# Last layer's attention: scores by query and again by key with four heads in the array's row groups, in place of a stacked copy through DRAM and transposed probabilities

## The chip, the cores and the metric

The kernel runs on the 8 NeuronCores of one Trainium2 chip. Two cores share one of the 4 sequences; they do the recurrent layers twice over and split the rows of the last layer between them, 256 queries each. The metric is the device time of the slowest core in microseconds (us), the median of several executions. Engine names: PE is TensorE (its weight loads stand apart as PEld), DVE is VectorE, ACT is ScalarE, POOL is GpSimd, SP is SyncE, which here only issues DMAs.

## The reference

Four layers run one after the other: an attention layer, two recurrent layers and a last attention layer with an MLP. Only the last one is touched. Its queries come from the 512 rows that layer 2 leaves; its keys and values from the 512 context rows and those 512 rows, 1024 in all, in 16 heads of 32 channels (`x` is the context here, `latents` the result of layer 2):

```python
        residual = latents
        h = jnp.concatenate([x, latents], axis=1)
        q = (latents @ q_w + q_b).reshape(b, k_len, NH, DH)
        kv = (h @ kv_w + kv_b).reshape(b, p + k_len, NH, DH, 2)
        kmat, v = (kv[..., 0], kv[..., 1])
        attn = jnp.einsum('bkhd,bnhd->bhkn', q, kmat) / DH
...
        attn = jnp.where(full_mask[:, None, None, :], attn, -jnp.inf)
        attn = jax.nn.softmax(attn.astype(jnp.float32), axis=-1).astype(q.dtype)
        attn_out = jnp.einsum('bhkn,bnhd->bkhd', attn, v).reshape(b, k_len, H)
        attn_out = attn_out @ out_w + out_b + residual
        out = rmsnorm(attn_out, postnorm_w)
        out = jax.nn.gelu(out @ mlp_w1 + mlp_b1) @ mlp_w2 + mlp_b2
        return out + residual
```

## The kernel before

All of it is `layer3` (line 1492), which starts behind a barrier of all engines at the end of the recurrent layers (line 1489). Constants: `P` = 128 partitions, `L` = 512, `LQ` = 256 queries of this core, `QT` = 2 tiles of 128 queries, `PH` = 16 heads of `PD` = 32 channels, `NK` = 1024 keys in `KT` = 8 tiles, `KP` = 4 pairs of key tiles, `CT` = 4 tiles of 128 channels (four heads each), PSUM in 8 banks of 512 fp32 columns. The context's keys and values, without biases, were made during the recurrent layers and stand in `of_context`.

Each engine runs its own list in order, held back by semaphores alone.

1. **Projections.** PE transposes the rows (L1684) and the core's queries `xq` (L1690), which DVE first has to pick out (L1827, L1829) with `l_half`, loaded by a DMA. `project` (L1677) then makes new keys and queries, L1700 the values. DVE adds the biases into `qf` (L1859, L1861), ACT rounds it to fp32r (L1962), POOL subtracts for the low part (L2029), and SP stores both parts to DRAM (L1645). The two `parts` buffers come free when the store has landed.
2. **Stack.** For each head SP fetches 96 rows of high and low parts, in four DMAs, into one of `SR` = 3 slots of `stack` (`fetch`, L1633). A slot is fetched anew only when both score tiles of the head that had it are made.
3. **Heads.** In steps, per head and query tile: two fp32r matmuls of 96 rows make 128 x 1024 scores (L1733), DVE adds the mask and takes the row's maximum in one instruction (L1891), ACT makes the exponentials and their sum (L1975). PE transposes the 128 x 128 pieces (L1720), ACT (L1968) and DVE (L1873) copy them out, PE multiplies them with the values, four in the array's column groups side by side (`mix`, L1746), DVE takes the four partial sums (L1899) and PE folds them (L1761). Once per four heads the reciprocals of the sums are spread (L1754, L1982) and applied (L1904) into `oT`.
4. **Tail.** Output weights (L1779), norm, MLP (L1796, L1807 to L1809) and the store of `out`. PE waits there for all of `oT`.

Of the kernel before, what the change touches and what calls it, by code (L numbers as in the profile page):

```python
# [4 lines left out]
F32 = mybir.dt.float32  # L5
# [12 lines left out]
LAG0, LAG3 = 3, 2  # L18
# [23 lines left out]
MT = MLP // P  # L42

# [13 lines left out]
class Chip:  # L57


    def __init__(self, nc, top):  # L60
# [19 lines left out]
        self.q3_parts = nc.dram_tensor("q3_parts", (2, C, LQ), F32, kind="Internal").ap()  # L80
        self.k3_parts = nc.dram_tensor("k3_parts", (2, C, NK), F32, kind="Internal").ap()
# [1409 lines left out]

def layer3(chip, t, of_context, ring):
# [3 lines left out]
    with ExitStack() as ctx:  # L1496
# [7 lines left out]
        vec = sb("l3_vec", [P, 3 * CT + MT])  # L1504
        bv = sb("l3_bv", [P, C])
# [6 lines left out]

        def values(s):
            return of_context[:, 2, s, :] if s < LT else vl[:, s - LT, :]

        mi = sb("l3_mi", [P, L], I32)
        fold = sb("l3_fold", [P, PD])
        parts = sb("l3_parts", [P, 2, 2, L], F32R)
        mb = sb("l3_mb", [P, NK])
        SR = 3  # L1520
        stack = sb("l3_stack", [P, SR, LQ + NK])

        TURNED3 = 8
        nmax = sb("l3_nmax", [P, QT * PH])
        den = sb("l3_den", [P, QT * PH])
        rden = sb("l3_rden", [P, QT * PH])
        rdx = sb("l3_rdx", [P, QT, P])
        rdT = sb("l3_rdT", [P, LQ])
        oT = sb("l3_oT", [P, CT, LQ])

        att = chip.rows[:, 0:QT, :]

# [3 lines left out]
        rms = sb("l3_rms", [P, QT])  # L1536

        with ExitStack() as attention:
            def own(name, shape):
                return attention.enter_context(nc.sbuf_tensor(name, shape, F32))  # L1540

            qT = own("l3_qT", [P, CT, LQ])
            part = own("l3_part", [P, 4, LQ])
            qf = own("l3_qf", [P, 2, L])
            vl = own("l3_v", [P, KT - LT, C])
            pr = own("l3_p", [P, 2 * QT, NK])
            pT = own("l3_pT", [P, TURNED3, 2 * LQ])
            nz = own("l3_nz", [P, 2, NK])
# [8 lines left out]
            "vec_loaded", "bv_loaded", "biases_loaded", "wo_loaded", *(f"m1_loaded{k}" for k in range(CT)), "h1_rounded", "h1_split", "m2_rounded", "m2_split", "consts_ready", "keymask_loaded",   # L1557
            "parts_stored0", "parts_stored1", "stacked0", "stacked1", "stacked2", *(f"m2_loaded{i}" for i in range(M2S)), "out_stored",
            "latent_mm", "proj_mm", "v_mm", "scores_mm", "turn_mm", "mix_mm", "spread_mm", "wo_mm", "fold_mm", "part_taken", "an_mm", "m1_mm", "m2_mm",
            "mb_ready", "qf_ready", "v_ready", "at_ready", "z_ready", "pT_dve", "rden_ready", "rdx_ready", "oT_ready",  # L1560
            "at_summed", "an_ready", "nT_ready", "res_ready", "out_ready", "dve_step", "half_loaded", "xq_ready",
            "latent_ready", "high_ready", "low_ready", "p_ready", "pT_act", "rdT_done", "squared", "meansq_ready", "rms_ready", "h1_ready")), "l3_")

        NS = PH * QT
        KP = KT // 2
        NT = PH * KP
        TURN0 = KP + 1

        def mix_step(m):

            return TURN0 + 2 * m + 1 + LAG3

        def fold_step(c):
            return mix_step(8 * c + 7) + 2


        takes_turn = ["pT_dve" if k % 2 and not (k // KP % 4 == 3 and k % KP == 1) else "pT_act" for k in range(NT)]
        taken = [takes_turn[:k + 1].count(takes_turn[k]) for k in range(NT)]

        def taken_by(signal, k):  # L1580

            return takes_turn[:k + 1].count(signal)

        mix_at = {mix_step(m): m for m in range(2 * PH)}
        fold_at = {fold_step(c): c for c in range(CT)}
        STEPS = fold_step(CT - 1) + 1
        takes = sorted([(k + TURN0, 0, ("turn", k)) for k in range(NT)]
                       + [(fold_step(c), 1 + i, (what, c)) for c in range(CT) for i, what in enumerate(("norm", "fold"))]
                       + [(STEPS + lt, 0, ("out", lt)) for lt in range(QT)])
        place = {what: at for at, (_, _, what) in enumerate(takes)}  # L1590
        emptied = [("rdT_done", i + 1) if what == "norm" else ("oT_ready", i + 1) if what == "fold"
                   else ("at_summed", i + 1) if what == "out" else (takes_turn[i], taken[i]) for _, _, (what, i) in takes]

# [7 lines left out]
        def ring_bank(what):  # L1601
            return bank[4 + place[what] % 3]


        PROJ = [(m, half) for m in range(CT) for half in (0, 1, None)]
        NP = len(PROJ)

        FIRST_FETCHES = (4, 6, 8)

        def width(i):  # L1610
            return LQ if PROJ[i][1] is None else L

        def projected(i):
            m, half = PROJ[i]
            if half is None:
                return chip.q3_parts[:, m * P:(m + 1) * P, :]
            return chip.k3_parts[:, m * P:(m + 1) * P, half * L:(half + 1) * L]

        def fetch(h):

            m, i = h // 4, h % SR
            if h >= SR:
                sp_.wait_ge(sem["scores_mm"], (h - SR + 1) * QT)
            if h % 4 == 0:
                for n in range(3 * m, 3 * m + 3):
                    sp_.wait_ge(sem[f"parts_stored{n % 2}"], 16 * (n // 2 + 1))
            d = slice(h * PD, (h + 1) * PD)
            q, k = stack[:, i, 0:LQ], stack[:, i, LQ:]
            for dst, src in ((k[0:PD, :], chip.k3_parts[0, d, :]),
                             (k[PD:3 * PD, :], chip.k3_parts[:, d, :]),  # L1630
                             (q[0:2 * PD, :], chip.q3_parts[:, d, :]),
                             (q[2 * PD:3 * PD, :], chip.q3_parts[1, d, :])):
                sp_.dma_start(dst, src).then_inc(sem[f"stacked{i}"], 16)  # L1633

        def high(i):

            return 1 if PROJ[i][1] is None else 0

        def sp():
            sp_.dma_start(half_pick[:, :], t["half"].partition_broadcast(P)).then_inc(sem["half_loaded"], 16)  # L1640
            sp_.dma_start(bv[:, :], t["l3_bv"].partition_broadcast(P)).then_inc(sem["bv_loaded"], 16)
            for i in range(NP):
                sp_.wait_ge(sem["high_ready"], i + 1)
                sp_.wait_ge(sem["low_ready"], i + 1)
                sp_.dma_start(projected(i).rearrange("n p l -> p n l"),  # L1645
                              parts[:, i % 2, :, 0:width(i)].bitcast(F32)).then_inc(sem[f"parts_stored{i % 2}"], 16)

                if i in FIRST_FETCHES:
                    fetch(FIRST_FETCHES.index(i))
            for h in range(SR, PH):  # L1650
                fetch(h)
                if h == SR:
                    sp_.dma_start(wo[:, :, :], t["l3_wo"]).then_inc(sem["wo_loaded"], 16)
                elif h - SR - 1 in range(CT):
                    k = h - SR - 1
                    sp_.dma_start(m1[:, k, :], t["l3_m1"][:, k, :]).then_inc(sem[f"m1_loaded{k}"], 16)

            sp_.wait_ge(sem["oT_ready"], CT)
            for q in range(MT // 2):
                if q >= M2S:  # L1660
                    sp_.wait_ge(sem["m2_split"], q - M2S + 1)
                sp_.dma_start(m2s[:, q % M2S, :, :], t["l3_m2"][q]).then_inc(sem[f"m2_loaded{q % M2S}"], 16)
            sp_.wait_ge(sem["out_ready"], QT)
            sp_.dma_start(t["out"], att[:, :, :]).then_inc(sem["out_stored"], 16)
            sp_.wait_ge(sem["out_stored"], 16)

        def pe():
            def project(i):
                m, half = PROJ[i]
                if i >= 8:  # L1670
                    pe_.wait_ge(sem["qf_ready"], i - 7)
                for k in range(CT):
                    if half is None:
                        w, x = wq, qT[:, k, :]
                    else:
                        w, x = wk, hT[:, k, :]
                    mm = pe_.matmul(bank[i % 8][:, 0:width(i)], w[:, k, m * P:(m + 1) * P], x,  # L1677
                                    start=k == 0, stop=k == CT - 1)
                mm.then_inc(sem["proj_mm"], 1)


            for c in range(CT):
                for m in range(LT):
# [10 lines left out]
            for i in range(NP):  # L1694
                if PROJ[i][1] != 0:
                    project(i)
# [501 lines left out]
```

## Time and profile before

| | us |
|---|---|
| median of 3 executions | 979.58 |
| the executions | 978.7, 979.58, 1048.63 |
| profiled execution, its own time | 981.53 |
| its span (slowest core, core 5) | 979.9 |
| spans of the other cores | 970.5 to 977.0 |
| busy in the span: PE, DVE, ACT, POOL | 827.5, 636.9, 361.9, 303.3 |

The profile is of one execution on its slowest core, times counted from the first instruction. Matmuls are pipelined and their ends are modelled. A matmul of plain fp32 operands stands as two records, one of fp32r operands or a transpose as one. The granted clock is TensorE's: 1.00 is 2.4 GHz, 0.50 is 1.2 GHz, and what lies between is a mean over a stretch.

### The profile page before, as it was taken

Reading aid. Unit: us, or ns where it says so; the run is one execution under the profiler, and the core shown is the slowest. Engines: PE = TensorE matmul, PEld = TensorE weight load, DVE = VectorE, ACT = ScalarE, POOL = GpSimd, SP = SyncE. Lnnn points to the kernel's source line nnn. Section 1 sums busy time; section 2 is a strip of 40 time slices with the busy share of each in tenths; the row PEclk is TensorE's granted clock in tenths of the full one; section 3 lists DMA queues with packets and bytes.
Section 4 is the critical chain, followed back from the end, with each engine's and each line's share of the span. In section 5 each row is a group of like instructions: output and inputs, shape, how many; then the busy total and the mean of one; then the engine's idle time right before and its main releaser. Section 6 shows DMA issues by size and latency. Waiting matters only on the chain. (4 is left out here: it accounts for less than half of the span.)

```text
span 979.9 us, 12709 instructions; the slowest of 8 cores (970.5 to 979.9 us)
## 1 busy us (share of the span) xinstructions
PE 827.5 (84%) x4480; PEld 511.5 (52%) x4480; DVE 636.9 (65%) x1144; ACT 361.9 (37%) x841; POOL 303.3 (31%) x283
## 2 busy tenths in 40 slices
PE   4888998944999899978999799889979766778897
PEld 1455555413774576546765467553545243444586
DVE  2488988653599788887977889993314153466332
ACT  1398988601224042231412214122122053345342
POOL 0012000033466574557645566553113100000000
PEclk9889999986899799987999789979998886798999
DMA  6454000016032012510224002303133444211130
GB/s 197 95 127 138 1 1 2 1 25 234 1 129 71 17 62 88 185 50 1 87 68 168 23 1 87 116 24 119 62 133 134 147 140 155 88 67 45 65 107 23
DMA packets 21551, 80.44 MB, mean 82 GB/s; under 512 B 3472, under 2 KB 8336, under 8 KB 14736
## 3 DMA queue, kind: packets, MB, share of 16 engines
q1 hardware_dynamic: 20480, 75.68, 23.6%
q10 hardware_dynamic: 1008, 3.95, 1.3%
q8 instruction: 36, 0.59, 0.3%
q14 instruction: 27, 0.22, 0.1%
HBM read 71.88 MB, written 7.73 MB: 81 GB/s over the span
## 5 line engine op out<-in xcount | busy, mean ns | idle before, releaser
L1388 POOL TENSOR_TENSOR rw_S<-rw_S,rw_recept 128x512 f32<-128x512 f32 x128 | 150.9, 1195 | 113.1 <-DVE rw_S L1061 92.7
L1061 DVE TENSOR_TENSOR_SCAN rw_S<-rw_decay,rw_s,psum 128x256 f32<-128x256 f32 x256 | 171.3, 728 | 2.8 <-ACT rw_decay L1331 1.4
L949 PE MATMUL psum<-rw_xm,weights 128*128 128x256 f32 x640 | 157.1, 394 | 7.1 <-DVE rw_xm L1151 7.1
L949 PEld LDWEIGHTS psum<-rw_xm,weights 128*128 128x128 f32 x640 | 119.0, 193 | 36.6 <-issue 12.9
L455 ACT ACTIVATE l_p<-l_nz,l_nmax 128x512 f32<-128x512 f32 x128 | 91.3, 715 | 28.5 <-DVE l_nmax L400 28.1
L273 PE MATMUL psum<-ident,l_p 128*128 128x128 f32 x512 | 83.0, 287 | 13.4 <-ACT l_pT L447 12.1
L273 PEld LDWEIGHTS psum<-ident,l_p 128*128 128x128 f32 x512 | 62.4, 146 | 52.5 <-ACT l_pT L447 30.8
L400 DVE CUSTOM_DVE_ANT_0 l_nz<-psum,l_mask 128x512 f32<-128x512 f32 x128 | 83.0, 684 | 5.2 <-PE psum L282 4.7
L1041 DVE TENSOR_TENSOR psum<-psum,rw_key 128x1024 f32<-128x1024 f32 x64 | 77.7, 1214 | 10.0 <-PE psum L851 9.9
L1891 DVE CUSTOM_DVE_ANT_0 l_nz<-psum,l_mb 128x1024 f32<-128x1024 f32 x32 | 39.0, 1221 | 41.0 <-PE psum L1733 39.6
L1975 ACT ACTIVATE l_p<-l_nz,l_nmax 128x1024 f32<-128x1024 f32 x32 | 36.8, 1149 | 60.4 <-DVE l_nmax L1891 60.4
L1142 DVE SCALAR_TENSOR_TENSOR rw_xm<-psum,rw_vec,rw_sx 128x256 f32<-128x256 f32 x80 | 33.0, 476 | 38.2 <-PE psum L967 38.1
L282 PE MATMUL psum<-l_ks,l_qs 96*128 96x512 bf16 x128 | 51.1, 402 | 4.5 <-DMA l_qs<-q_parts 4.1
L1733 PE MATMUL psum<-l_stack 96*128 96x512 f32 x64 | 27.5, 520 | 32.1 <-DMA l_stack<-q_parts 30.3
L380 DVE COPY l_pT<-psum 128x512 f32<-128x512 f32 x64 | 44.1, 689 | 14.1 <-PE psum L273 14.1
L1442 POOL TENSOR_TENSOR rw_xm<-rw_xm,rw_xa 128x512 f32<-128x512 f32 x40 | 46.2, 1177 | 18.9 <-DVE rw_xm L1142 18.8
L851 PEld LDWEIGHTS psum<-rw_value_parts,pick 32*128 32x128 f32 x512 | 35.7, 188 | 28.6 <-issue 20.0
L851 PE MATMUL psum<-rw_value_parts,pick 32*128 32x256 f32 x512 | 48.9, 308 | 2.1 <-DVE rw_S L1061 2.1
L1720 PE MATMUL psum<-ident,l_p 128*128 128x128 f32 x256 | 43.6, 319 | 3.0 <-ACT l_p L1975 2.4
L1720 PEld LDWEIGHTS psum<-ident,l_p 128*128 128x128 f32 x256 | 33.4, 163 | 21.7 <-issue 12.8
L2036 POOL TENSOR_TENSOR l_rms<-l_meansq,exponent 128x1 f32<-128x1 f32 x2 | 1.1, 558 | 134.2 <-ACT l_meansq L1996 134.2
L865 PE MATMUL psum<-rw_S,places 128*32 128x256 f32 x512 | 37.5, 414 | 0.0
(215 smaller groups left out, 1368.5 us busy)
## 6 DMA issues: line engine op xcount, KB each, us to landing
weights<-in_rw_w SPq DMA_DIRECT2D x32, 1024.0 KB, 5.0
k_parts<-l_parts SPq DMA_DIRECT2D x8, 512.0 KB, 5.4
l_stack<-k_parts SPq DMA_DIRECT2D x16, 256.0 KB
l_m<-in_l_m SPq DMA_DIRECT2D x4, 1024.0 KB, 13.9
l_m<-in_l_m SPq DMA_DIRECT2D x8, 512.0 KB, 3.8
weights<-in_l_wk SPq DMA_DIRECT2D x2, 1024.0 KB, 7.8
weights<-in_l_wv SPq DMA_DIRECT2D x2, 1024.0 KB, 5.1
l_stack<-k_parts SPq DMA_DIRECT2D x16, 128.0 KB
```

The lines of the kernel that those rows point to most:

```text
L273: mm = pe_.transpose(ps[:, lt * P:(lt + 1) * P], pr[:, n % (3 * LT), s * P:(s + 1) * P], ident[:, :])
L282: pe_.matmul(bank[n % 3], qs[:, head(h), lt * P:(lt + 1) * P], ks[:, head(h) // HEADS_K, :], start=True, stop=True).then_inc(sem["scores_m ...
L380: dve_.tensor_copy(pT[:, k % TURNED, :], bank[3 + place[("turn", k)] % 3]).then_inc(sem["pT_dve"], 1)
L400: dve_.tensor_tensor_reduce(out=nz[:, n % 3, :], in0=bank[n % 3], in1=mask[:, n % LT, :], scale=-1.0, scalar=3.0e38, op0=ALU.add, op1=ALU. ...
L455: act_.activation(pr[:, n % (3 * LT), :], nz[:, n % 3, :], ACT.Exp, scale=-1.0, bias=nmax[:, n:n + 1], accum_out=den[:, n:n + 1]).then_inc ...
L851: mm = pe_.matmul(bank[qn % 2 * 2 + b][:, i * LC:(i + 1) * LC], pick[rows, jj // 4, :], value_parts[rows, duo % 2, part, g % 2 * LC:(g % 2 ...
L949: mm = pe_.matmul(ps[:, part * LC:(part + 1) * LC], weight[:, k, m * P:(m + 1) * P], x[:, k, :], start=k == 0, stop=k == CT - 1)
L1041: dve_.tensor_tensor(quad, quad, key[item % 2][:, g, :].unsqueeze(1).broadcast_to([P, 4, LC]), ALU.mult).then_inc(sem["kv_ready"], 1)
L1061: mm = dve_.tensor_tensor_scan(S[:, (4 * qn + i) % SLOTS, 1:LC + 1], decay[item % 2][:, g, :], bank[qn % 2 * 2 + b][:, half * LC:(half + 1 ...
L1388: pool_.tensor_tensor(x, x, recept[item % 2][:, g, :].unsqueeze(1).broadcast_to([P, 2, LC]), ALU.mult).then_inc(sem["rS_ready"], 1)
L1442: pool_.tensor_tensor(x, x, xa[:, 2 * u:2 * u + 2, 1:LC + 1], ALU.add).then_inc(sem["mix_ready"], 1)
L1720: mm = pe_.transpose(ps[:, (i * QT + lt) * P:(i * QT + lt + 1) * P], pr[:, (h * QT + lt) % (2 * QT), s * P:(s + 1) * P], ident[:, :])
```

## The change

The last layer's attention is written anew; the tail and everything ahead of the layer stay.

- Scores are made **twice**. First by query (step `a`): for each head, query tile and half of the keys one fp32 matmul of 32 rows, 128 x 512, and one DVE instruction that adds the mask and keeps the row's maximum alone (64 tiles). Then by key (step `b`): for each pair of key tiles and each of four heads, 128 keys x 256 queries, with the mask and the maximum (split in two fp32r parts) added by a second matmul of 3 rows. ACT's exponential reads PSUM and writes the probabilities already turned (`pT`), which step `pv` multiplies with the values.
- Four heads of a channel tile stand at partitions 0, 32, 64, 96, so each score matmul takes one row group of the array. Operands are plain fp32; there is no `stack`, no parts, no store and fetch, no transposes of probabilities, no folds.
- The sums over keys come from POOL adding the first three pairs (`sum`, 128 x 2048) and matmuls with ones (`den`); DVE takes the reciprocal and multiplies (`norm`), ACT adds the values' bias.
- All PSUM tiles but those of `b` (banks 0 to 3) and of `pv` and `den` (bank 7) go round a ring of banks 4 to 6: a tile waits until the one three before it is taken.
- SP loads the output weights and the four parts of the first MLP matrix at once, in five DMAs of 1 MB.
- The order on each engine comes from a table of offsets, sorted.

```diff
-LAG0, LAG3 = 3, 2
+LAG0 = 3
+LATENT_AT = {"lat": (-344.42, 58.08), "take_lat": -136.1, "qt": (-112.28, 23.79), "take_qt": -83.89, "ck": 5.89,
...
+PERIOD = 22.0
+TILES_A = 4 * QT * 2
...
+    def before(self, tile):
+
+        n = self.index[tile] - 3
...
+        return ("tile_act" if engine == "ACT" else "tile_dve"), self(engine, kind, *self.tiles[n][1:])
...
-            for h in range(SR, PH):
-                fetch(h)
...
+            sp_.dma_start(wo[:, :, :], t["l3_wo"]).then_inc(sem["wo_loaded"], 16)
+            for k in range(CT):
+                sp_.dma_start(m1[:, k, :], t["l3_m1"][:, k, :]).then_inc(sem[f"m1_loaded{k}"], 16)
...
+            def scores(e):
+                ps, (_, g, n) = free_tile(e), e
+                lt, half, r = n // 8, n // 4 % 2, n % 4
+                rows = slice(PD * r, PD * r + PD)
...
+                pe_.matmul(ps, qT[rows, g, lt * P:(lt + 1) * P], keys, start=True, stop=True).then_inc(sem["tile_mm"], 1)
...
+            def keys_scores(g, kp):
...
+                for i in range(2):
+                    s = 2 * kp + i
+                    cols = slice(i * LQ, (i + 1) * LQ)
+                    for r in range(4):
+                        rows = slice(PD * r, PD * r + PD)
+                        if i == 0 and (g or kp):
+                            pe_.wait_ge(sem["exp_ready"], n_exp(g, kp, r) - 4)
...
+                        pe_.matmul(bank[r][:, cols], keys, qT[rows, g, :], start=True, stop=False)
+                    for r in range(4):
+                        rows = slice(PD * r, PD * r + 3)
+                        mm = pe_.matmul(bank[r][:, cols], key_rows[rows, s * P:(s + 1) * P], top_rows[rows, g % 2, :],
+                                        start=False, stop=True)
...
+            def mix(g, kp):
+                pe_.wait_ge(sem["exp_ready"], n_exp(g, kp, 3))
...
+                        mm = pe_.matmul(bank[7][PD * r:PD * r + PD, 0:LQ], values(s)[:, g * P + PD * r:g * P + PD * r + PD],
+                                        pT[:, (KP * g + kp) % 3, r, i * LQ:(i + 1) * LQ], start=s == 0, stop=s == KT - 1)
...
+            def denominators(g):
+                pe_.wait_ge(sem["sum_ready"], at("POOL", "sum", g, 1))
...
+                            mm = pe_.matmul(bank[7][PD * r:PD * r + PD, LQ:2 * LQ], ones[:, :], source[:, r, i * LQ:(i + 1) * LQ],
...
+            def maximum(g, n):
...
+                dve_.tensor_tensor_reduce(
+                    out=scratch[:, n % 2, :], in0=tile(("a", g, n)), in1=mb[:, half * L:(half + 1) * L], scale=-1.0, scalar=3.0e38,
+                    op0=ALU.add, op1=ALU.min, accum_out=halves_top[:, g, lt, half, r:r + 1]).then_inc(sem["tile_dve"], 1)
...
+            def normalised(g):
...
+                chain.step(dve_.reciprocal(rd[:, :], bank[7][:, LQ:2 * LQ]))
+                chain.settle()
+                dve_.tensor_tensor(scaled[:, g % 2, :], bank[7][:, 0:LQ], rd[:, :], ALU.mult).then_inc(sem["norm_ready"], 1)
...
+                act_.activation(pT[:, n % 3, r, :], bank[r], ACT.Exp).then_inc(sem["exp_ready"], 1)
...
+                pool_.tensor_tensor(p_sum[:, :, :], first, second, ALU.add).then_inc(sem["sum_ready"], 1)
```

On PE, in the middle of the heads, the kernel before goes round transposes of probabilities (`l_p`), scores from the stacked parts (`l_stack`) and a product with the values, and at the end of four heads the spread of the reciprocals (`l_rdx`) and the fold:

```order
L1720 MATMUL psum<-ident,l_p 128x128 x8
L1733 MATMUL psum<-l_stack 128x512 x2
L1746 MATMUL psum<-l_pT,of_context 32x256 x4
L1754 MATMUL psum<-ident,l_rdx 128x128 x2
L1761 MATMUL psum<-l_part,l_fold 32x256 x4
```

In the same place the changed kernel has one pair of key tiles between two products with values: `a` (L1724, for the next four heads), `b` (L1745 and its 3 rows in L1748), `den` (L1772) and `pv` (L1762).

```order
L1724 MATMUL psum<-l_kT,l_qT 128x512 x2
L1745 MATMUL psum<-l_qT,of_context 128x256 x4
L1748 MATMUL psum<-l_top_rows,l_key_rows 128x256 x4
L1745 MATMUL psum<-l_qT,of_context 128x256 x4
L1748 MATMUL psum<-l_top_rows,l_key_rows 128x256 x4
L1724 MATMUL psum<-of_context,l_qT 128x512 x3
L1772 MATMUL psum<-l_p_sum,l_ones 32x256 x8
L1772 MATMUL psum<-l_pT,l_ones 32x256 x8
L1724 MATMUL psum<-of_context,l_qT 128x512
```

The transposes and the stacked scores are gone from PE; its list now changes between matmuls of 128, of 32 and of 3 rows and of 32 columns, 55 changes of the array's shape in the whole attention.

At the end of the attention, PE's list of the changed kernel, for the last four heads, where no `a` is left (L1801 is the output weights):

```order
L1762 MATMUL psum<-l_pT,of_context 32x256 x8
L1745 MATMUL psum<-l_qT,l_kT 128x256 x4
L1748 MATMUL psum<-l_top_rows,l_key_rows 128x256 x4
L1745 MATMUL psum<-l_qT,l_kT 128x256 x4
L1748 MATMUL psum<-l_top_rows,l_key_rows 128x256 x4
L1762 MATMUL psum<-l_pT,of_context 32x256 x8
L1762 MATMUL psum<-l_pT,l_v 32x256 x16
L1772 MATMUL psum<-l_p_sum,l_ones 32x256 x8
L1772 MATMUL psum<-l_pT,l_ones 32x256 x8
L1801 MATMUL psum<-weights,l_oT 128x512 x8
```

There `den` waits for POOL's second addition, and DVE's and ACT's last steps follow it.

## Rows read from the trace of the kernel before

**Rows 1.** Busy time by stage of core 5 (windows in us, count in brackets).
```profile
core 5: us, PE busy (x) PEld busy (x) DVE busy (x) ACT busy (x) POOL busy (x), PEclk, DMA share, GB/s
728.40:912.70 184.30, 137.06 (x744) 77.13 (x744) 83.97 (x148) 70.09 (x123) 13.04 (x12) 0.83 0.32 106
912.70:979.90 67.20, 59.33 (x248) 47.31 (x248) 22.13 (x36) 23.09 (x47) 1.12 (x2) 0.95 0.22 71
...
924.70:975.00 50.30, 50.26 (x225) 42.42 (x223) 17.38 (x28) 21.24 (x41) 0.00 (x0) 0.99 0.18 53
```
**Rows 2.** Chain that ended last, 728.4 to 912.7 us: two of the pieces.
```profile
by line: DMA l_stack<-q_parts 29.5%; SPq L1633 19.8%; DMA k_parts<-l_parts 7.8%; PE psum L1720 5.9%; DMA q_parts<-l_parts 5.2%; issue 4.4%; PE psum L1677 4.4%; PE psum L1733 3.8%; PE psum L1746 2.8%; POOL l_parts L2029 2.2%; DMA l_half<-in_
...
757.49 9.51 DMA q_parts<-l_parts
...
794.07 15.96 DMA l_stack<-q_parts
```
**Rows 3.** Waits, 784 to 912.7 us: who for whom, total, times, longest.
```profile
ACT l_p L1975 <- DVE l_nmax L1891: 60.4, 30, 7.0
DVE l_nz L1891 <- PE psum L1733: 39.6, 18, 6.5
...
PE psum L1733 <- DMA l_stack<-q_parts: 30.3, 12, 6.0
```
**Rows 4.** Timeline of PE at the first projections (start, us, records).
```profile
734.05 1.41 PE L1690 MATMUL psum<-ident,l_xq 128*128 128x128 f32 x8 [3.60 <-DVE l_xq L1829]
736.14 6.35 PE L1677 MATMUL psum<-of_context,weights 128*128 128x512 f32 x8 [0.69 <-ACT l_qT L1954]
742.33 1.89 PE L1677 MATMUL psum<-l_qT,weights 128*128 128x256 f32 x8
744.05 3.60 PE L1677 MATMUL psum<-of_context,weights 128*128 128x512 f32 x8
```
**Rows 5.** Chain in the tail: products of 256 and 512 columns.
```profile
938.42 3.45 PE psum L1796 x16
941.88 0.23 PE psum L1807
```
**Rows 6.** Timeline of PE in a recurrent layer: three row groups of 32.
```profile
329.34 1.10 PE L967 MATMUL psum<-rw_tm,rw_w 32*128 32x256 f32 x10 [0.79 <-DVE rw_xm L1142]
...
330.10 0.38 PE L967 MATMUL psum<-rw_tm,rw_w 32*128 32x256 f32 x2
```
**Rows 7.** Chain at the attention's end.
```profile
907.72 0.57 PE psum L1746 x8
...
910.83 0.64 PE psum L1754 x4
...
912.22 0.44 DVE l_oT L1904
```
**Rows 8.** Groups by line and form: busy, mean ns of one, idle before.
```profile
L400 DVE CUSTOM_DVE_ANT_0 l_nz<-psum,l_mask 128x512 f32<-128x512 f32 x128 | 83.0, 684 | 5.2 <-PE psum L282 4.7 <-ACT l_p L455 0.5
...
L1968 ACT ACTIVATE l_pT<-psum 128x512 f32<-128x512 f32 x36 | 20.6, 581 | 3.2 <-PE psum L1720 3.2
...
L1982 ACT ACTIVATE l_rdT<-psum 128x256 f32<-128x256 f32 x4 | 1.5, 368 | 2.0 <-PE psum L1754 2.0
...
L1388 POOL TENSOR_TENSOR rw_S<-rw_S,rw_recept 128x512 f32<-128x512 f32 x128 | 150.9, 1195 | 113.1 <-DVE rw_S L1061 92.7 <-ACT rw_S L1212 11.4 <-ACT rw_recept L1305 9.1
...
L1084 DVE RECIPROCAL rw_rstd<-rw_rstd 128x32 f32<-128x32 f32 x8 | 2.7, 332 | 6.0 <-ACT rw_rstd L1250 6.0
...
L1880 DVE RECIPROCAL l_rden<-l_den 128x8 f32<-128x8 f32 x4 | 0.8, 193 | 0.0
```
**Rows 9.** DMA issues: KB each, median us from issue to landing.
```profile
l_m<-in_l_m SPq DMA_DIRECT2D x4, 1024.0 KB, 13.9
...
l_mi<-in_keymask ACTq DMA_DIRECT2D x1, 256.0 KB, 4.9
...
l_half<-in_half SPq DMA_DIRECT2D x1, 1.0 KB, 3.4
```

More of the change, by code:

```diff
@@ L1489, in rwkv @@
         nc.all_engine_barrier()
+LATENT_AT = {"lat": (-344.42, 58.08), "take_lat": -136.1, "qt": (-112.28, 23.79), "take_qt": -83.89, "ck": 5.89,
+             "k": -76.47, "take_k": -69.0, "q": -44.94, "take_q": -14.28, "v": (-8.04, -2.32, 7.61, 18.36),
+             "take_v": 3.74, "a": (-13.4, 1.02), "max": -15.01, "top": -10.68, "x": 9.61, "row": 13.37,
+             "b": (11.54, 4.43), "exp": (2.28, 0.44), "pv": 11.76, "sum": 22.14, "den": 41.34, "norm": 26.34,
+             "bias": 83.01}
@@ new lines, in latent_timeline @@
+def latent_timeline():
+    return [(engine, e) for _, _, engine, e in sorted((key, n, engine, e) for n, (key, engine, e) in enumerate(latent_plan()))]
+LATENT_SIGNALS = {
+    ("PE", "lat"): "tile_mm", ("PE", "qt"): "tile_mm", ("PE", "k"): "tile_mm", ("PE", "q"): "tile_mm", ("PE", "v"): "tile_mm",
+    ("PE", "a"): "tile_mm", ("PE", "x"): "tile_mm", ("PE", "pv"): "pv_mm", ("PE", "den"): "den_mm",
+    ("ACT", "take_lat"): "tile_act", ("ACT", "take_qt"): "tile_act", ("ACT", "take_k"): "tile_act", ("ACT", "take_v"): "tile_act",
+    ("ACT", "row"): "tile_act", ("ACT", "exp"): "exp_ready", ("ACT", "bias"): "oT_ready",
+    ("DVE", "take_q"): "tile_dve", ("DVE", "max"): "tile_dve", ("DVE", "top"): "top_ready", ("DVE", "ck"): "ck_ready",
+    ("DVE", "norm"): "norm_ready", ("POOL", "sum"): "sum_ready",
+}
@@ L1573, in fold_step @@
[L1573 to L1592, printed above, removed]
+            "vec_loaded", "biases_loaded", "wo_loaded", *(f"m1_loaded{k}" for k in range(CT)), "keymask_loaded", "half_loaded",
@@ L1595, in layer3, with tile, n_exp @@
+        takers = [("ACT", "take_lat", c) for c in range(CT)]
+        def tile(e):
+            return bank[4 + at.index[e] % 3]
+        def n_exp(g, kp, r):
+            return 4 * (KP * g + kp) + r + 1
         M2_LAG = 4
@@ L1619, in fetch @@
[L1619 to L1633, printed above, removed]
@@ L1667, in pe @@
         def pe():
[L1668 to L1679, printed above, removed]
@@ L1682, in pe, with free_tile @@
[L1682 to L1687 removed]
+            def free_tile(e):
+                before = at.before(e)
+                if before:
+                    pe_.wait_ge(sem[before[0]], before[1])
+                return tile(e)
@@ L1737, in mix @@
-            def mix(m):
-                h, half = divmod(m, 2)
-                if half == 0 and h:
-                    pe_.wait_ge(sem["part_taken"], h)
-                last = h * KP + 2 * half + 1
-                for signal in ("pT_act", "pT_dve"):
-                    pe_.wait_ge(sem[signal], taken_by(signal, last))
-                for q in range(4):
-                    k, i = h * KP + 2 * half + q // 2, q % 2
-                    mm = pe_.matmul(bank[7][32 * q:32 * q + 32, 0:LQ], values(4 * half + q)[:, h * PD:(h + 1) * PD],
-                                    pT[:, k % TURNED3, i * LQ:(i + 1) * LQ], start=half == 0, stop=half == 1)
-                mm.then_inc(sem["mix_mm"], 1)
@@ new lines, in pe @@
+            pe_.wait_ge(sem["consts_ready"], 3)
+            for engine, e in events:
+                if engine != "PE":
+                    continue
+                if e[0] == "lat":
+                    latents(e)
+                elif e[0] == "qt":
+                    queries(e)
+                elif e[0] in ("k", "q", "v"):
+                    project(e)
+                elif e[0] == "a":
+                    scores(e)
+                elif e[0] == "x":
+                    spread_tops(e)
+                elif e[0] == "b":
+                    keys_scores(*e[1:])
+                elif e[0] == "pv":
+                    mix(*e[1:])
+                elif e[0] == "den":
+                    denominators(e[1])
@@ new lines, in normalised @@
+            def normalised(g):
+                dve_.wait_ge(sem["den_mm"], at("PE", "den", g))
+                if g >= 2:
+                    dve_.wait_ge(sem["oT_ready"], at("ACT", "bias", g - 2))
+                chain.step(dve_.reciprocal(rd[:, :], bank[7][:, LQ:2 * LQ]))
+                chain.settle()
+                dve_.tensor_tensor(scaled[:, g % 2, :], bank[7][:, 0:LQ], rd[:, :], ALU.mult).then_inc(sem["norm_ready"], 1)
+            for engine, e in events:
+                if engine != "DVE":
+                    continue
+                if e[0] == "ck":
+                    context_bias(e[1])
+                elif e[0] == "take_q":
+                    take_queries(e[1])
+                elif e[0] == "max":
+                    maximum(*e[1:])
+                elif e[0] == "top":
+                    tops_of(e[1])
+                elif e[0] == "norm":
+                    normalised(e[1])
@@ L1917, in dve @@
+            dve_.wait_ge(sem["biases_loaded"], 2 * 16)
+            for m in range(QT):
+                dve_.tensor_tensor(att[:, m, :], xq[:, m, :], bo[:, :], ALU.add).then_inc(sem["at_ready"], 1)
             dve_.wait_ge(sem["at_ready"], QT)
@@ new lines, in add_bias @@
+            def add_bias(g):
+                act_.wait_ge(sem["norm_ready"], at("DVE", "norm", g))
+                act_.activation(oT[:, g, :], scaled[:, g % 2, :], ACT.Identity,
+                                bias=vec[:, 3 * CT + MT + g:3 * CT + MT + g + 1]).then_inc(sem["oT_ready"], 1)
+            for engine, e in events:
+                if engine != "ACT":
+                    continue
+                if e[0] == "take_lat":
+                    take_latents(e[1])
+                elif e[0] == "take_qt":
+                    take_queries(e[1])
+                elif e[0] == "take_k":
+                    take_keys(e[1])
+                elif e[0] == "take_v":
+                    take_values(e[1])
+                elif e[0] == "row":
+                    row(e[1])
+                elif e[0] == "exp":
+                    exponent(*e[1:])
+                elif e[0] == "bias":
+                    add_bias(e[1])
```

498 lines of the change are left out of this document (230 added, 268 removed).

## The prediction

> **What bounds the kernel now.** I read the stages first. From the barrier to the output weights the last attention takes 184.3 us of the span [rows 1], with PE occupied for 137.1, DVE for 84.0 and ACT for 70.1: no engine is full. Then the chain of waits of that stretch: its largest share, 29.5%, is fetches into the stack, 19.8% SP issuing them, 13% stores to DRAM, single pieces of 9.5 and 16.0 us, while the matmuls it names are near a sixth together [rows 2]. Then who waits: ACT 60.4 us for DVE's maxima, DVE 39.6 us for scores, PE 30.3 us for the stack [rows 3]; one chain of idle engines with the fetches at its head. The stage is bound by the trip through DRAM. PE's granted clock is a mean of 0.83 there, against 0.99 in the MLP, where PE hardly pauses [rows 1].
>
> **What goes.** The stores, the fetches, 256 transposes, the copies of turned probabilities, the folds. None of it is replaced by DMA on the path. What is late next must be read from the engines' own loads, so I sum each.
>
> **DVE, ACT, POOL in the new stage.** DVE: 64 tiles of `a` at 0.684 [rows 8] are 43.8 us; 8 instructions of biases at about 0.44 [rows 7], 16 tiny ones at about 0.19 [rows 8], and four `norm`. A `norm` is a reciprocal of 256 columns: 0.193 us for 8 and 0.332 for 32 columns [rows 8] make 0.0058 per column, so 1.6 us, and a product of 0.44 as the old one took [rows 7]. Together 59 us. ACT: 64 exponentials and 14 copies of 128 x 512 at 0.58, eight smaller instructions at 0.37 [rows 8], two more us for key rows and table: 50 us. POOL: 8 additions of 2048 columns, four times 1.195 [rows 8], 38 us. All are far under 184.3 and under PE's sum, which follows. None is counted but where PE waits for it.
>
> **PE, the new bound.** Its first projection can start at 735.5, when the transposes of `xq` end (734.05 + 1.41); before, it waited for their copy until 736.1 [rows 4]. From there, at the full clock:
>
> - A plain fp32 product of 256 columns costs 0.43: eight of them, 16 records, take 3.45 [rows 5]. One of 512 columns costs 0.86. Keys and values are 32 of the latter, 27.6; queries 16 of the former, 6.9. Sum 34.5 us.
> - `b`: 16 pairs of key tiles, each with two sets of four matmuls in four row groups, plain fp32, and two sets of four fp32r ones with 3 rows. Do the groups run side by side? In the recurrent layers six plain fp32 matmuls of 32 rows and 256 columns, two for each of three row groups, 12 records, run from 329.34 to 330.48, 1.14 us [rows 6]; one after the other they would need 6 x 0.43 = 2.6, side by side 0.86 and an end. So a set costs 0.43, a set of 3 rows half of the 0.23 of a 512-column fp32r product [rows 5], 0.115. A pair is 1.09 us, 16 of them 17.4.
> - `pv` and `den`: 48 sets of four in column groups at 0.43: 20.6. The old `mix` was this set and took 0.57 with the change of shape around it [rows 7]; the 0.14 between is my price of a change. 55 changes cost 7.7 us.
> - The spread of the maxima: four times 0.64, as the old spread [rows 7], 2.6.
> - `a`: 64 matmuls, 0.86 each, in row groups. The trace has none of this kind in a ring of three banks. Three side by side would cost 0.29 each, 18.6 together, if DVE always kept up. Alone, 0.86 each, 55. In between stands DVE, which frees a bank each 0.684 us while PE waits or does other work. I take that nearest row: 43.8 us.
>
> What packing leaves is PSUM's emptying. The Trainium skill (TensorEngine Tiling, PSUM Bottleneck) says that row groups speed the array and not the copy out, which may then bind. By it `a` costs 0.684 each, as I chose; by the array's rows alone, 0.29, and the sum would be 25 us lower.
>
> The sum is 34.5 + 17.4 + 20.6 + 7.7 + 2.6 + 43.8 = 126.6, so 862.1.
>
> The skill's measured gain for four row groups (TensorE: Matmul & The Clock Gate, Measured speedup vs the span model) is 3.07, not 4: by that, as an estimate, `b` would cost 5 us more. The three groups in rows 6 show no such loss, and the measurement decides.
>
> **The end.** The last `den` waits for POOL's second addition: two of 4.8 us follow one another from the second pair's exponentials, beside about 8 us of exponentials (two pairs at 2.3) and products; I count 2 us of wait. Then reciprocal 1.6, product 0.44, ACT's bias 0.37, hand-overs 0.3: 4.7 in all, so 866.8.
>
> **The clock.** After PE's pause for `xq` the first four projections took 6.35 us at the lower level, 3.60 later at the higher one [rows 4]: 2.8 us that stay. PE will be occupied nearly throughout, as in the MLP, but waits short times for DVE in the first `a`, so I add 1.4 us for some pieces at 1.2 GHz. With 1.0 for `l_half`, next, that is 5.2, and PE reaches the output weights at 872.0, against 912.7.
>
> **What is moved.** SP's old list held 83 DMAs ahead of the tail, 64 of them fetches; now it issues `l_half` and then 5 MB of weights at once. `l_half` landed after 3.4 us [rows 9] and all of `xq` hangs on it; the 1 MB loads behind it may cost it 0 to 2 us, and I count 1.0. The weights, 13.9 us to landing [rows 9], are not asked for until 872. The mask (4.9 us) is asked for at about 748, by the first maximum. DVE's residual sum, once early, stands behind the last `norm`; two instructions lie beside the output product. The tail itself, 67.2 us [rows 1], is unchanged.
>
> So the stage shortens by 912.7 - 872.0 = 40.7. Against the profiled execution's 981.53 that gives 940.8; the median of the runs is 1.95 lower, so I predict **939**. The price of `a` alone moves it from 914 to 950, the clock from 935 to 961.
>
> **Rivals.**
>
> 1. *PE does not wait for DVE at all.* `a` hides behind `b` and `pv`, 0.29 each: 25 us less, 914. For it: DVE's 59 us fit twice into PE's time. Against: PE's list has up to three or four `a` in a row, and a ring of three banks stops it at the fourth.
> 2. *The clock stays as low as now.* At the 0.83 of rows 1 the 126.6 become 152.5, 25.9 more instead of the 4.2 counted: 961. At 0.75, 977. For it: row and column groups with short waits between; behind PE's pause for `xq` the clock was at the lower level [rows 4]. Against: PE pauses for microseconds now and will for tenths.
> 3. *Row groups run one after the other, and it gets slower.* Then a pair of `b` costs 8 x 0.43 + 8 x 0.115 = 4.36 instead of 1.09, 52 us more, and `a` 55 instead of 43.8: 939 + 64 = 1003. It decides from a pair of 3.6 us on, where the 40.7 are used up. For it: four groups, and 3-row matmuls, stand nowhere in the trace. Against: rows 6, three groups of the same form.
> **How the numbers follow.** A measurement of this kernel tells about 2% from no change, 19.6 us: faster is under 960, slower over 999. My forecast gets 0.64 (its own range 928 to 952), rival 1 0.13, rival 2 0.17, rival 3 0.06. Faster: 0.64 + 0.13 + half of rival 2, 0.08, make 0.85; within 2%: the rest of rival 2, 0.09; slower: 0.06. The range reaches halfway into rivals 1 and 2: 917 to 966.
>
> **What would show it.** In the changed profile: PE at the output weights near 872; a pair of `b` starting and ending within 1.1 to 1.5 us with its four heads starting within hundredths of one another; mean spacing of `a` near 0.7; DVE and ACT occupied for under 65 us each in the stage; a granted clock over 0.9. It is wrong if the four heads start 0.4 us apart, if PE's idle time before `a` and `b` exceeds 15 us, or if the granted clock stays near 0.8.

## The result, and the profile after

The changed kernel takes 942.17 us, the median of four executions (938.71 to 943.33). Its ratio to the kernel before is 0.9617 (95% interval 0.9573 to 0.966); of 979.58 us that is a gain of 37.5 us, with 33 and 42 as bounds. 939 us and a gain of 40.7 were forecast. Executions that were slow, with cores of one die held at a lower clock, are left out of every ratio, and of every median in the experiments; the two of before over 1040 us in that set were such.

The profiled execution took 938.71 us, its slowest core (core 0) 937.4. First the stages, as in [rows 1]: barrier to output weights, the tail, and from the first projection to the output weights on core 0 and on core 5.

```profile
core 0: us, PE busy (x) PEld busy (x) DVE busy (x) ACT busy (x) POOL busy (x), PEclk, DMA share, GB/s
724.46:870.83 146.37, 132.90 (x1033) 71.84 (x1033) 66.27 (x172) 47.13 (x88) 36.26 (x8) 0.93 0.12 42
870.83:937.40 66.57, 59.57 (x248) 46.63 (x248) 22.64 (x37) 23.16 (x47) 1.12 (x2) 0.98 0.21 72
...
733.43:870.83 137.40, 128.04 (x1010) 67.75 (x1009) 62.07 (x162) 44.36 (x83) 36.26 (x8) 0.95 0.10 33
...
core 5: us, PE busy (x) PEld busy (x) DVE busy (x) ACT busy (x) POOL busy (x), PEclk, DMA share, GB/s
731.07:865.26 134.19, 126.50 (x1009) 67.15 (x1008) 60.63 (x162) 44.27 (x83) 36.27 (x8) 0.96 0.08 30
```

184.3 us have become 146.4, and the tail is what it was. PE is occupied for 132.9 of the 146.4, and DMA moves 42 GB/s where it moved 106. The stage began 3.9 us earlier in this execution than in the one shown of before; that is not the change's doing, since the cores of one execution differ by more.

The chain of waits of the stage now names PE's lines where [rows 2] had fetches and SP. The pieces after the first row are the start, tiles of `a` (L1724, two records each) with their neighbours, a pair of `b` without anything between (L1745, L1748) and the end.

```profile
by line: PE psum L1724 22.6%; PE psum L1710 11.1%; PE psum L1706 10.8%; PE psum L1762 7.4%; PE psum L1745 7.3%; POOL l_p_sum L2062 6.2%; PE psum L1708 5.0%; PE psum L1772 4.0%; DVE l_rd L1900 3.6%; DVE l_top L1886 3.5%; DMA l_half<-in_half 
...
724.52 4.94 DMA l_half<-in_half
...
733.64 8.73 PE psum L1706 x16
...
749.26 1.11 PE psum L1724 x4
...
754.91 1.90 PE psum L1724 x6
...
769.36 1.06 PE psum L1724 x4
...
781.95 2.59 PE psum L1724 x8
...
786.52 3.63 PE psum L1710 x8
...
792.61 1.92 PE psum L1708 x8
...
795.59 1.00 PE psum L1762 x16
...
798.74 1.00 PE psum L1762 x16
799.74 1.05 PE psum L1724 x2
...
806.45 1.00 PE psum L1762 x16
...
811.02 1.91 PE psum L1772 x32
...
849.85 0.64 PE psum L1745 x8
850.49 0.12 PE psum L1748 x4
850.61 0.43 PE psum L1745 x8
851.04 0.12 PE psum L1748 x4
851.16 1.00 PE psum L1762 x16
...
856.72 4.55 POOL l_p_sum L2062
...
866.01 1.98 PE psum L1772 x32
...
868.01 1.77 DVE l_rd L1900
...
869.80 0.44 DVE l_scaled L1902
...
870.26 0.52 ACT l_oT L2000
```

The waits, as [rows 3]: DVE now waits for PE's tiles of `a`, ACT for PE's `b`, and PE's weight loads for `a` for 8.1 us in all for DVE.

```profile
ACT l_pT L1996 <- PE psum L1748: 40.7, 16, 6.3
DVE l_scratch L1878 <- PE psum L1724: 39.0, 25, 5.7
...
PEld psum L1724 <- DVE l_halves_top L1878: 8.1, 15, 1.1
```

Last, two engines at one moment. The minimum over 8 columns (L1886) takes 2.52 us on DVE, until 822.30; the second fence is POOL, whose addition ends at 817.74 + 4.53 = 822.27:

```profile
819.78 2.52 DVE L1886 TENSOR_TENSOR l_top<-l_halves_top 128x8 f32<-128x8 f32 x1
822.33 0.17 DVE L1888 CAST l_top_high<-l_top 128x8 fp32r<-128x8 f32 x1
...
822.62 0.17 DVE L1892 TENSOR_TENSOR l_tops<-l_top,l_top_high 128x8 f32<-128x8 f32 x1
```
```profile
817.74 4.53 POOL L2062 TENSOR_TENSOR l_p_sum<-l_p_sum,l_pT 128x2048 f32<-128x2048 f32 x1
```

### The profile page after: what moved, and what is told of

It reads as the page before. It is cut to its first block and busy times, and to the rows that moved or that the text cites. A ratio compares the mean times of both kernels' runs of the same rounds, so it can differ in the third digit from the quotient of the medians.

```text
span 937.4 us, 13136 instructions; the slowest of 8 cores (930.4 to 937.4 us)
## 1 busy us (share of the span) xinstructions
PE 820.6 (88%) x4768; PEld 502.6 (54%) x4768; DVE 619.7 (66%) x1168; ACT 338.9 (36%) x806; POOL 326.7 (35%) x279
## 5 line engine op out<-in xcount | busy, mean ns | idle before, releaser
L272 PE MATMUL psum<-ident,l_p 128*128 128x128 f32 x512 | 82.6, 286 | 14.6 <-ACT l_pT L446 13.3
L272 PEld LDWEIGHTS psum<-ident,l_p 128*128 128x128 f32 x512 | 61.8, 145 | 54.2 <-ACT l_pT L446 30.9
L1878 DVE CUSTOM_DVE_ANT_0 l_scratch<-psum,l_mb 128x512 f32<-128x512 f32 x64 | 41.9, 688 | 39.1 <-PE psum L1724 39.0
L2062 POOL TENSOR_TENSOR l_p_sum<-l_pT 128x2048 f32<-128x2048 f32 x4 | 18.1, 4529 | 103.5 <-ACT l_pT L1996 73.3
L1996 ACT ACTIVATE l_pT<-psum 128x512 f32<-128x512 f32 x64 | 33.0, 603 | 40.7 <-PE psum L1748 40.7
L486 POOL TENSOR_TENSOR l_rstd<-l_shifted,exponent 128x1 f32<-128x1 f32 x4 | 2.2, 550 | 112.9 <-ACT l_shifted L474 112.9
L446 ACT ACTIVATE l_pT<-psum 128x512 f32<-128x512 f32 x64 | 37.1, 580 | 0.6 <-PE psum L272 0.5
L966 PE MATMUL psum<-rw_tm,rw_w 32*128 32x256 f32 x128 | 23.2, 477 | 14.5 <-DVE rw_xm L1141 12.0
```

The costliest lines, as they stand in the source:

```text
L272: mm = pe_.transpose(ps[:, lt * P:(lt + 1) * P], pr[:, n % (3 * LT), s * P:(s + 1) * P], ident[:, :])
L1878: dve_.tensor_tensor_reduce(out=scratch[:, n % 2, :], in0=tile(("a", g, n)), in1=mb[:, half * L:(half + 1) * L], scale=-1.0, scalar=3.0e38 ...
```

## The experiments

The theory after the result: the gain is the trip through DRAM; what stands in its place is PE's own queue. Rivals: the old stage was bound by handovers and not by DRAM; row groups have no part in the gain; POOL or DVE bound the new stage.

**1. The kernel before without most fetches.**

```diff
             m, i = h // 4, h % SR
             if h >= SR:
-                sp_.wait_ge(sem["scores_mm"], (h - SR + 1) * QT)
+                return
...
-                if lt == 0:
+                if lt == 0 and h < SR:
                     pe_.wait_ge(sem[f"stacked{i}"], 4 * 16 * (h // SR + 1))
```

> The kernel before, but only the first three heads are fetched into the stack; the other 13 read the stale slots, and nothing waits for DRAM after the third fetch (52 of 64 fetches left out; stores, weights, scores, maxima, transposes all stay; the attention's output is not the reference's). Theory: the trip through DRAM bounds the stage of before. The chain gives the fetches and their issue 49% of 184.3 us; without them what is left is PE's own 137 us and the start, so the stage should take 143 to 158 us and the kernel 938 to 955 us. Rival: the stage is bound by the handovers between scores, maxima and exponentials (ACT waits 60.4 us for DVE), and the fetches are late only because the slots come free late: then the kernel takes 970 us or more.

937.78 us, ratio 0.9565 (0.9548 to 0.9581), just under what the theory forecast. The row is the slowest core's stage; before had 184.30 [rows 1].

```profile
726.00:867.22 141.22, 120.46 (x744) 68.47 (x744) 82.26 (x148) 69.59 (x123) 13.09 (x13) 0.93 0.30 93
```

The 43 us are the trip, as the first view of [rows 2] said, and the handovers were its consequence: ACT's wait for the maxima, 60.4 us in [rows 3], is 19.9 us here. PE ran the same 744 records in 120.5 us instead of 137.1, the granted clock being 0.93 instead of 0.83; times the clock both are near 113 (112.0 and 113.8). So about as much as the whole rewriting gained lay in the wait for DRAM, and the two kernels' engine work is worth about the same.

**2. `b` head by head.** The loops over key tiles and heads change places:

```diff
-                for i in range(2):
-                    for r in range(4):
+                for r in range(4):
+                    for i in range(2):
```

> The changed kernel with the scores by key issued head by head (a head's two key tiles and their two 3-row products, then the next head's) instead of the four heads in turn within each key tile. Same instructions, same result, another order. Theory: the four row groups run side by side only when neighbours in PE's queue use different groups; then a pair takes up to 8 x 0.43 + 8 x 0.115 = 4.4 us instead of 1.4, and 16 pairs add up to 48 us: 970 to 990 us. Rival: the groups' order doesn't matter, because the gain lies in the missing DRAM trip alone: 938 to 946 us.

960.32 us, ratio 0.9798 (0.9774 to 0.9822): 18 us more than the changed kernel, and by neither theory's number. Its chain shows a pair with nothing between, 857.58 to 860.50:

```profile
857.58 0.62 PE psum L1745 x2
858.21 0.12 PE psum L1747
858.32 0.43 PE psum L1745 x4
...
860.38 0.12 PE psum L1747
860.50 1.80 PE psum L1760 x13
```

From the first projection to the output weights on its core 2, and on its slowest, core 0:

```profile
730.27:873.30 143.03, 137.86 (x1011) 80.91 (x1009) 61.82 (x162) 47.28 (x84) 36.27 (x8) 0.96 0.12 34
...
736.58:890.19 153.61, 148.43 (x1010) 86.41 (x1009) 61.91 (x162) 47.41 (x83) 36.22 (x8) 0.90 0.10 31
```

The pair takes 2.92 us instead of 1.31. So the order in the queue does decide how many groups overlap, but it is not all or nothing: where one head ends and the next begins, two still run together (four records in each middle step of 0.55 us), and 4.4 us were too much. Of 16 x 1.6 = 26 us most vanish, it seems where tiles of `a` stand between: at one clock (0.96) the way from first projection to output weights is 143.03 us against 134.19, 8.8 more. The rest of the 18 us comes with the clock, 0.90 on the slowest core where the changed kernel's had 0.95. So the row groups do have a part in the gain.

**3. Half of the maxima.** `TILES_A = 4 * QT` instead of `4 * QT * 2`, `half` always 0.

> The changed kernel with the maxima taken over the first 512 keys only (32 score tiles and 32 maxima left out; the maximum is then over half of the keys, and the softmax is still shifted by one value per query). It prices a tile of the scores by query. By the prediction's 0.684 us the stage loses 21.9 us (about 920), by the 0.52 that the changed kernel's trace gives (33.0 us for 64) 16.5 us (about 925), by 0.29, PE never waiting for DVE, 9.3 us (about 933). Rival: the tiles fill time in which PE would wait for exponentials anyway, and nothing is gained: 938 to 943.

935.09 us, ratio 0.9534 (0.9498 to 0.957), 7 us less. Two cores, first projection to output weights, and a row of the waits of the first:

```profile
728.01:853.19 125.18, 112.65 (x946) 59.39 (x944) 49.33 (x98) 44.64 (x84) 36.25 (x8) 0.95 0.11 39
...
734.01:864.35 130.34, 117.82 (x946) 61.81 (x945) 49.34 (x98) 44.38 (x83) 36.23 (x8) 0.91 0.11 37
```
```profile
PE psum L1730 <- DVE l_tops L1892: 6.6, 2, 3.8
```

At clock 0.95 the 32 tiles were worth 137.40 - 125.18 = 12.2 us, 0.38 each, and not 0.684; against core 5 of the changed kernel, at 0.96, it is 9.0. PE's occupied time fell by more, 128.04 - 112.65 = 15.4 us or 0.48 a tile, and 3.2 of it came back as idle time: PE now waits 6.6 us for `l_top` before the spreads (last row), where it waited 2.6. Three cores were granted only 0.91 or 0.92. The time of the slowest core shows 7 of the 12.

**4. The changed kernel again, and three of its small terms.**

> The changed kernel itself once more, on the chip and beside the runs of the three next ones, whose effects are a few us: about 0.962 of the kernel before, 938 to 944 us.

940.49 us, 0.9596 (0.9558 to 0.9633). One of its cores kept the full clock nearly throughout and gives the base for small effects:

```profile
734.57:865.28 130.71, 123.01 (x1010) 65.82 (x1008) 60.59 (x163) 44.42 (x84) 36.25 (x8) 0.99 0.13 41
```

*`l_top` with one operand in SBUF.*

```diff
-                chain.step(dve_.tensor_tensor(top[:, :, :], halves_top[:, g, :, 0, :], halves_top[:, g, :, 1, :], ALU.min))
+                chain.step(dve_.tensor_reduce(top[:, :, :, 0], halves_top[:, g, :, :, :].rearrange("p l h r -> p l r h"), axis=AX.X, op=ALU.min))
```

> The changed kernel with the two small tensor-by-tensor operations of l_top (minimum over the two halves, difference of value and rounded value) written as reductions of one SBUF operand (one small multiplication by -1 added); same result. In the changed kernel's trace the first of them, of 8 columns, took 0.17, 0.54, 2.52 and 2.52 us and three times ended within 0.03 us of the end of POOL's running addition. Theory: a DVE operation with two operands in SBUF waits until POOL's addition ends. Then all small operations of l_top take under 0.3 us in all four groups, and the kernel gains 2 to 4.6 us. Rivals: the copies of l_top wait for POOL too, then the wait moves to the next of them, still ends with POOL's addition, and nothing is gained; or the wait has another cause, and the reduction itself takes 2.5 us.

942.81 us, 0.9607 (0.9582 to 0.9632): nothing gained, and the trace says why. The reduction runs at once, and the copy behind it waits, 819.91 + 4.52 = 824.43:

```profile
821.95 0.17 DVE L1886 TENSOR_REDUCE l_top<-l_halves_top 128x8 f32<-128x16 f32 x1
822.15 2.30 DVE L1888 CAST l_top_high<-l_top 128x8 fp32r<-128x8 f32 x1
```
```profile
819.91 4.52 POOL L2063 TENSOR_TENSOR l_p_sum<-l_p_sum,l_pT 128x2048 f32<-128x2048 f32 x1
```

The theory held for the reduction and was too narrow: the first rival's copies wait as well.

*The last sums on PE.* The last group's POOL additions go; `add_columns` sums each pair behind its `pv`:

```diff
-            if kp in (1, 2):
+            if kp in (1, 2) and g < CT - 1:
...
+                if g == CT - 1 and kp < KP - 1:
+                    mm = add_columns(g, kp)
```

> The changed kernel, but for the last group the two additions on POOL are left out and PE sums all four pairs itself (32 products with the ones instead of 16, in a bank of its own, three quarters of them right behind their pv). Theory: the end of the stage waits for POOL, 1.4 us of PE's wait and the 16 products behind it; now the last 8 products end about 865.0 where the sums ended at 868.0, so the stage is 3.0 us shorter, 935 to 941 us. Rival: the 16 products more (1.9 us) push pv, and the exponentials that wait for it, back by what is gained: no change within 1 us.

942.08 us, 0.9596 (0.9575 to 0.9617). On a core at clock 0.98 the way is 130.30 us against 130.71 at 0.99: the rival's answer. POOL's 9 us in the chain's end, and PE's 1.4 us of wait, cost about 0.4.

*`l_half` alone in the queue.*

```diff
+            sp_.wait_ge(sem["half_loaded"], 16)
             sp_.dma_start(wo[:, :, :], t["l3_wo"]).then_inc(sem["wo_loaded"], 16)
```

> The changed kernel, but SP waits for the 1 KB of l_half before it issues the 5 MB of weights. Theory: the weights behind it delay l_half; it lands after 3.4 us instead of 4.9, and PE's first projection starts 1.5 us earlier against the stage's start: 1.5 us less in all. Rival: l_half takes as long without them, or PE then waits for the transposes' copies instead, which ACT issues late behind its four DMAs: under 0.5 us.

941.89 us, 0.9601 (0.9576 to 0.9626). `l_half` took 2.5 to 5.2 us on the eight cores (median 3.8), 3.4 to 5.6 in the changed kernel's profile (4.8), 2.5 to 4.4 in that of before (2.6): the spread is wider than the effect sought, and no gain shows.

**5. Cheap scores for the maximum.** Queries and keys are written once more in bf16 for `a` alone; and `l_top` becomes one reduction:

```diff
-                pe_.matmul(ps, qT[rows, g, lt * P:(lt + 1) * P], keys,
+                pe_.matmul(ps, round_q[rows, g, lt * P:(lt + 1) * P], keys,
...
+                dve_.tensor_reduce(columns[:, :, :, 0], halves_top[:, g, :, :, :].rearrange("p l h r -> p l r h"), axis=AX.X,
+                                   op=ALU.min).then_inc(sem["top_ready"], 1)
```

> The changed kernel with the scores by query (those that only give the maximum) in bf16: queries and keys are written once more in bf16 (4 more on DVE from PSUM, 4 from SBUF, 4 on ACT), the shift is then the rounded scores' maximum, the softmax itself still comes from the exact scores by key. Theory: PE's queue is the bound, and half of these tiles less gave 9.0 us less from the first projection to the output weights; all of them nearly free should give up to 18, less what appears as waits for DVE (6.6 us of waits before the spreads in the run with half the maxima): 925 to 934 us. Rival: DVE, 0.72 us for each of 64 maxima, sets the pace where they stand together, PE waits instead and its clock falls: 936 to 943.

935.87 us, 0.9532 (0.9485 to 0.9578), between theory and rival: three of the six executions took 929.8 to 932.5 us, and three 939.2 to 941.7, with two cores at a mean clock of 0.90 or 0.91. Two cores of one of the latter, and one `l_top` of the first:

```profile
728.16:853.26 125.10, 105.45 (x946) 57.96 (x945) 67.91 (x170) 46.60 (x87) 36.27 (x8) 0.93 0.09 36
...
733.10:869.69 136.59, 121.56 (x947) 65.30 (x945) 67.40 (x170) 46.83 (x88) 36.26 (x8) 0.76 0.12 36
```
```profile
805.35 3.98 DVE L1890 TENSOR_TENSOR l_top<-l_halves_top 128x8 f32<-128x8 f32 x1
```

PE's work shrinks as the theory says (123.0 to 105.5 us), but PE waits more: it is idle for 19.7 us on the first core where it was for 7.7, and 5.9 of that stand before the spreads, for `l_top`. Where the clock was granted at 0.76 the same list took 11.5 us longer; that the waits cause the low clock, as the rival has it, is not shown.

> The changed kernel with l_top as a single reduction (minimum over the halves straight into the column that is spread; the difference of value and rounded value is left out, so the shift is the rounded maximum for numerator and denominator alike). After the run with one operand: not only two operands in SBUF wait for POOL but a copy from SBUF to SBUF too, a reduction does not. Theory: all four l_top take 0.17 us, and the waits of PE before the spread (0.77 and 0.16 to 1.82 us) are gone: 130.7 us from first projection to output weights at full clock become about 129.5; the median moves by less than 2 us. Rival: the reduction waits as well, 2.5 us.

936.18 us, 0.9557 (0.9518 to 0.9596). Two cores of it:

```profile
729.39:857.45 128.06, 121.28 (x1011) 65.04 (x1009) 55.44 (x150) 44.40 (x84) 36.30 (x8) 1.00 0.10 38
...
732.66:862.37 129.71, 122.93 (x1011) 65.65 (x1009) 55.52 (x150) 44.53 (x84) 36.29 (x8) 0.99 0.13 40
```

All four `l_top` take 0.17 us, also under POOL's running additions. At clock 0.99 the way is 129.71 us instead of 130.71, 1.0 less, where I had counted on 1.2; the 128.06 of the best core owe the rest to a clock of 1.00. PE's idle time is 6.8 us on every core, where in the changed kernel's second run it was 7.7 on two cores and 9.4 on six: the edit is worth 0.9 us of waits on some cores and 2.6 on the others.

> The last two edits together: the scores by query in bf16 and l_top as one reduction. If the waits before the spread in the run with half the maxima (2.8 and 3.8 us) came from l_top behind POOL's additions, this gains 3 to 6 us over the run with rounded maxima alone: 921 to 929. If they are waits for the maxima themselves, nothing more: as the first run of this set.

923.99 us (922.31 to 925.34), 0.9414 (0.9386 to 0.9442): faster than both kernels, 17 us below the changed one. Its slowest core:

```profile
738.62:854.51 115.89, 102.11 (x946) 56.10 (x945) 57.65 (x158) 46.51 (x87) 36.36 (x8) 0.95 0.11 40
```

The reduction alone is worth 0.9 to 2.6 us of PE's waits; beside the cheap tiles it takes 5.9 of the 19.7 away (13.8 are left here), the whole wait before the spreads. All cores keep a clock of 0.95 or 0.96, which makes it 9 against the best core of the run with rounded maxima (125.10 to 115.89).

> The last one with two key projections moved ahead of the transposes of xq in PE's order, and the two biases of the tail loaded by SP, so that ACT takes the first transposes sooner. The first projection then starts about 5 us after the stage's start instead of 7, beside l_half, and hides it: 1 to 3 us less, 918 to 927. Rival: the first transposes' copies or the clock eat it: no change.

929.46 us, 0.9473 (0.9426 to 0.952): the first projection does start sooner (732.07 - 728.05 = 4.0 us after the first transpose on core 7, against 7.5 on core 6 of the run above), but it is given back. The way from there is 118.96 us on the best core, and two cores were granted 0.79 and needed 132; the two executions without such cores took 924.6 and 925.4 us, no less than the run above. The rival with the clock held.

## Why the prediction was right, and where not

- **The bound.** Right, and shown by experiment 1: without the trip the old stage loses 43 us. The handovers of [rows 3] had the fetches at their head.
- **The sum.** 126.6 and an end of 4.7 at full clock are 131.3 us from the first projection on; the core at clock 0.99 took 130.71. But the sum is right by terms that miss in opposite directions.
- **`a`, the failed step.** "I take that nearest row: 43.8 us": every tile at DVE's 0.684. If each moment on core 0 counts for the record that started last, `a` has 33.0 us of PE's time, 0.52 a tile; the chain gives L1724 22.6% of 146.37, 33.1. A tile is two records, so the chain's pieces are two tiles in 1.06 or 1.11, three in 1.90 and four in 2.59. The first sixteen, which stand among the projections, took 10.3 us with their waits for DVE, 0.65 each: there DVE's pace was nearly right. But 41 of the others stand beside pairs of `b`. Against a pair's 1.31 alone, a pair with one tile took 2.15 (796.59 to 798.74), with three 2.46 (790.15 to 792.61), with five 3.57 (807.45 to 811.02): three or five tiles add 0.38 to 0.45 each. Four added 0.41 each, and 0.68 where DVE's reciprocal fell among them (812.93 to 816.95). The prediction left out that `a` and `b` run at the same time. DVE waited 39.0 us for PE. Rival 1 fell too: its 0.29 shows nowhere, as two tiles alone take 0.53 each.
- **`b`, the other half of it.** A pair alone takes 1.31 (chain), 21.0 for 16; the forecast was 1.09, 17.4, or 19.7 with one change of shape each. The four heads of a key tile did start together, eight records in 0.64 us, and rival 3 fell. But counted as above, `b` has 28.1 us of PE's time, 10.7 more than its 17.4. In 19.7 us records of both run at once, so how they share them is a convention; together they have 61.1 us where 61.2 were counted. That the two errors cancel is luck. By the Trainium skill's factor for four row groups (TensorE: Matmul & The Clock Gate, Measured speedup vs the span model), 3.07, 16 pairs of 4.36 would be 22.7, an estimate. The trace gives 21.0, and within the pair the second set takes 0.43 and 0.12, as counted: what is more stands in the first set (0.64), behind the change of shape.
- **`pv`, `den` and the change of shape.** 1.00 for 16 records and 1.91 to 1.98 for 32, where 0.86 and 1.72 with a change of 0.14 stood: right to about 0.1.
- **DVE's small operations.** "16 tiny ones at about 0.19": the first of four took 0.17, 0.54, 2.52 and 2.52 us on core 0. The Trainium skill (SBUF — State Buffer, Who interferes with whom) has the rule that I hadn't counted: a DVE operation with two inputs in SBUF contends with a POOL operation that reads SBUF, a copy in a mode that uses two ports contends too and is blocked until a POOL operation that came first has ended, a reduction never contends. The trace agrees in all three parts (2.52, 2.30 and 0.17 us). The waits of PE that go with it are 0.9 to 2.6 us (experiment 5).
- **The end.** PE's wait for POOL 1.41 (2.0), reciprocal 1.77 (1.6), product 0.44, bias 0.52 (0.37). The last three and their hand-overs are 2.84 us, where 2.7 stood. That POOL's additions there cost hardly anything, experiment 4 shows.
- **The start.** `l_half` took 4.94 us on core 0, 1.5 more than the row; I had counted 1.0 and given the weights as the cause. The medians of experiment 4's last run, 3.8 without the weights against 4.8, point to that cause, but the spread over the cores does not show it. PE's first projection came 9.0 us after the stage's begin, where 7.1 and that 1.0 stood; the stage is 146.4 us long instead of 143.6, and 0.9 of the 2.8 lies here, the rest behind it.
- **The clock.** Over 0.9, as named: 0.95 from the first projection on core 0. PE is occupied for 128.04 us there and for 123.01 on the core at 0.99: 5.0 us, where 4.2 stood. Rival 2 fell. ACT's 47 us lie near the 50 of the forecast; DVE's 66 are 7 more than its 59, 5 of them the small operations, and just over the 65 that were named as a sign.

## What to carry to other kernels

Ask of a wait that heads a chain what the rest of the chain would be worth without it: here one edit that left the fetches out gave the whole gain. A sum of PE's terms can come out to the microsecond while two of them miss by eleven each, so check steps that interleave both where each stands alone and where they run together: a price taken from the engine that empties the banks held where nothing stood beside the tiles (0.65 each), and not beside other work (0.38 to 0.45). Count the records of one matmul before dividing by them. Work made cheaper gives part of its gain back where the next wait stands; take away both at once, as the last but one run did.

## What the runs showed of the hardware

- An 8-column DVE operation waits for the rest of POOL's running 128 x 2048 addition (4.53 us): 2.52 us with two operands in SBUF, 2.30 as a copy, 3.98 in the run with rounded maxima; a reduction of the same columns takes 0.17. DVE's maxima, one operand in PSUM, take 0.69 us beside the same additions.
- One list of PE takes 125.1 us on a core granted 0.93 and 136.6 on one granted 0.76, in one execution. What made the clocks differ between cores with the same work stays open.
- Four row groups in a pair of `b` take 1.31 us when the heads alternate and 2.92 when each head's products stand together.
- One plain fp32 tile of `a` (32 rows, 512 columns) alone takes 1.05 us to the next matmul, and two in different row groups 1.06.
